# Two transformer blocks on 8 cores: the end of layer 0's attention reordered, early columns for its second norm, and layer 1's gate rows moved into layer 1's attention

## The chip, the cores and the metric

One Trainium2 chip, all of its 8 cores. The metric is the device time of one launch in microseconds (us), that of the slowest core. Before the change the median of 3 runs is 148.74 us (148.35 to 149.56).

## The reference

The input x is (2, 512, 144) in float32, with one conditioning row of 144 values for each of the two sequences. Two blocks follow each other. Each block computes `mod = silu(c) @ W + b` and splits it into six rows: shift, scale and gate of the attention, and shift, scale and gate of the feed-forward part.

```
h = norm(x) * (1 + scale_a) + shift_a
x = x + gate_a * (softmax(q k^T / 3) v) @ wo        # 16 heads of 9 features
h = norm(x) * (1 + scale_m) + shift_m
block 0: x = x + gate_m * (gelu(h @ fc1 + b) @ fc2 + b)      # 576 hidden features
block 1: x = x + gate_m * sum over the top 2 of 4 experts    # 576 hidden features each
```

There are four norms, numbered 0 to 3: norms 0 and 1 belong to block 0, norms 2 and 3 to block 1.

## The kernel before, in words

**Tiling.** Core c holds one sequence (c // 4) in full, as four tiles of 128 tokens, with its own tile first. Block 0 runs on all four tiles, since every core needs keys and values of the whole sequence. In block 1 each core computes queries, and all that follows the attention, for its own tile alone. No core talks to another.

**Engines.** Every engine has its own program, written out by hand, and they meet at semaphores. TensorE (PE) runs its instructions strictly in the order of the `tensor` function, so a wait for one of them holds up all that follow. VectorE (DVE) takes row maxima, moves small tiles and does the norms' statistics. ScalarE (ACT) does exponentials, GELU and most copies out of PSUM. GpSimd (POOL) splits operands into bf16 parts and multiplies weights by gate rows. SyncE (SP) issues all transfers but one at the start, in the order in which they are written.

**Modulation.** `columns(n)` (L632) computes shift and scale of norm n as columns: four multiplications with accumulation on DVE from `ada_m` and `ada_r`. `modulation(n)` (L643) folds them with the norm's weights into `ab_a` and `ab_b`. Before the change the columns of norms 1 and 2 are computed where they are needed, in the stages around the end of layer 0's attention. `gate_row(n)` (L876) computes one gate row, broadcast over the partitions, by four float32 matmul instructions: rows 0 and 1 (layer 0) early in layer 0's attention, rows 2 and 3 (layer 1) between `down(1)` and the first fc1 matmuls of layer 0's second half. ACT copies each to `gates`. POOL then multiplies `wo`, `w2` and `b2` by them.

**Attention.** Layer 0 has 32 units (4 query tiles times 8 pairs of heads), layer 1 has 8. For each unit PE computes scores twice. `for_max` (L938) puts queries on the partitions, DVE reduces them to row maxima (`row_max`, L652), POOL writes the maxima into the queries as two more features (`max_parts`, L280), PE transposes these queries (`less_queries`, L998), and DVE or ACT copies them out (`less_out`). `less_max` (L979) then computes the scores less the maximum with keys on the partitions, ACT takes the exponential (`exponential`, L450), and `group_outputs` (L1034) multiplies by the values. Two units make a group; four groups fill a query tile. `outputs_to_tokens` (L1053), `outputs` (L668), `tokens_to_heads` (L1063), `heads_out` (L472) and `project_heads` (L1085) bring a tile's output through transposes and the projection to the residual (L679). The loop at L1099 runs LAG = 4 steps past the last unit: in these steps PE has, interleaved, the last four `less_max`, four halves of groups, the third tile's transposes, and `transpose_z(1, 0)`, the transposes of norm 1's first half.

**After it**, PE has the last half groups, the first half's fc1 matmuls (`up_main_features`, `up_tail_features`) with the fourth tile's outputs between them, `down(0)` and `down(1)`, the second half's transposes and fc1, `down(2)`, `transpose_z(2, 0)`, `down(3)`, and layer 1's projections. `keep_warm` (L830) issues matmuls whose results nobody reads. In layer 1's attention there are 13 of them ahead of the `for_max` calls: two for each unit up to the fifth, one for each of the last three.

## Time and profile before

| | |
|---|---|
| median of 3 runs | 148.74 us (148.35 to 149.56) |
| the profiled execution's own time | 149.97 us |
| its span, slowest core (core 4) | 148.2 us |
| spans of the other cores | 145.7 to 146.5 us |
| PE busy | 127.9 us, 86% of the span |
| DVE busy | 102.6 us, 69% |
| ACT busy | 77.4 us, 52% |
| POOL busy | 71.4 us, 48% |
| share of the chain that ended last | PE 40%, POOL 21%, DVE 15%, issue 14% |

The span runs from the first to the last instruction of a core; the execution's own time lies 1.77 us above it. Shares of busy time are means over stages with different limits. Starts of the same instruction differ between cores by some tenths of a us, so where one stretch is followed closely, all rows come from one core. In the rows of a timeline the first number is the start, the second the time from the first to the last instruction of the row, both in us; then come engine, line, operation, output and input; square brackets give the idle time of the engine just before and what ended it.

### The profile page before, as it was taken

How to read it: one execution, taken by the hardware profiler on the slowest of the kernel's cores; microseconds unless marked ns; L12 is line 12 of the kernel's file. 1: busy time of each engine (PE TensorE's matmuls, PEld its weight loads, DVE VectorE, ACT ScalarE, POOL GpSimd, SP SyncE). 2: the span in 40 equal slices, each digit the busy share in tenths (PEclk: the TensorE clock that was granted, in tenths of full speed). 3: DMA queues.
4: the chain of work that ended last, by engine and by line, in shares of the span. 5: the costliest groups of instructions: out<-in, count | busy, mean ns of one | idle time of the engine just before them, and what ended most of it. 6: DMA issues, size and time to landing. Idle time of an engine off the chain costs nothing.

```text
span 148.2 us, 4554 instructions; the slowest of 8 cores (145.7 to 148.2 us)
## 1 busy us (share of the span) xinstructions
PE 127.9 (86%) x1541; PEld 78.8 (53%) x1547; DVE 102.6 (69%) x248; ACT 77.4 (52%) x116; POOL 71.4 (48%) x160
## 2 busy tenths in 40 slices
PE   5879988789999888888999999897987797688993
PEld 1245645445555554445567486744742355337982
DVE  0573878688899777878978288458439959535651
ACT  4513563778895766566777411821571578501510
POOL 7412676778877777776473022110501249910200
PEclk9999999999999999999999999996589999999999
DMA  3867999439800000000000000000000000000000
GB/s 77 181 198 202 242 226 186 125 111 98 322 7 4 4 0 7 0 2 4 0 4 4 0 0 0 9 0 0 0 0 0 4 0 4 0 0 0 7 0 20
DMA packets 5592, 7.59 MB, mean 51 GB/s; under 512 B 349, under 2 KB 4608, under 8 KB 5341
## 3 DMA queue, kind: packets, MB, share of 16 engines
q1 hardware_dynamic: 5427, 7.16, 20.6%
q8 instruction: 13, 0.21, 0.6%
q10 hardware_dynamic: 144, 0.15, 0.3%
q14 instruction: 8, 0.07, 0.2%
HBM read 7.24 MB, written 0.07 MB: 49 GB/s over the span
## 4 chain that ended last, share of the span: by engine, by line
PE 40%; POOL 21%; DVE 15%; issue 14%; ACT 3%; DMA 3%; POOLq 1%; DVEq 1%; ACTq 0%
POOL wR L269 5%; PE ps L1048 4%; DVE mx L661 4%; PE ps L1281 4%; POOL wR L271 4%; POOL w_rest L271 4%; PE ps L1169 3%; PE ps L1251 3%; PE ps L994 3%; DMA X<-in_x 3%; PE ps L976 2%; PE ps L858 2%; PE ps L1149 2%; PE ps L833 2%; PE ps L934 2%
## 5 line engine op out<-in xcount | busy, mean ns | idle before, releaser
L661 DVE TENSOR_REDUCE mx<-ps 128x2 f32<-128x1024 f32 x40 | 48.0, 1222 | 6.7 <-PE ps L976 6.1
L459 ACT ACTIVATE prob<-ps 128x1024 f32<-128x1024 f32 x40 | 40.3, 1024 | 11.1 <-PE ps L994 10.1
L1048 PE MATMUL ps<-prob,vS 128*32 128x128 f32 x640 | 25.4, 278 | 0.7 <-ACT prob L459 0.7
L833 PE MATMUL ps<-warm 128*128 128x512 bf16 x58 | 18.6, 430 | 3.4 <-DVE warm L683 1.6
L1048 PEld LDWEIGHTS ps<-prob,vS 128*32 128x32 f32 x640 | 15.2, 109 | 8.4 <-issue 7.0
L994 PE MATMUL ps<-qmT,kT 56*128 56x128 bf16 x320 | 16.5, 218 | 1.6 <-DVE qmT L666 0.8
L976 PE MATMUL ps<-kT,qT 54*128 54x512 bf16 x80 | 15.8, 383 | 1.6 <-ACT prob L459 1.1
L262 POOL TENSOR_TENSOR rstd<-ve,minus_half 128x2 f32<-128x2 f32 (+1 forms) x7 | 4.9, 697 | 20.4 <-DVE ve L578 20.4
L994 PEld LDWEIGHTS ps<-qmT,kT 56*128 56x128 bf16 x320 | 9.7, 94 | 8.8 <-issue 8.3
L286 POOL CAST qk<-mx 128x4 bf16<-128x4 f32 x20 | 4.0, 200 | 16.7 <-DVE mx L661 14.8
L833 PEld LDWEIGHTS ps<-warm 128*128 128x128 bf16 x64 | 6.1, 106 | 9.9 <-issue 7.4
L269 POOL TENSOR_SCALAR wR<-w_rest,cst 102x288 bf16<-102x288 f32 (+1 forms) x20 | 10.3, 516 | 1.9 <-POOL w_rest L271 1.7
L212 POOL CAST qk<-qk 128x432 bf16<-128x432 f32 (+2 forms) x8 | 4.0, 505 | 12.0 <-ACT qk L401 11.8
L301 POOL TENSOR_TENSOR w<-w,gates 128x288 f32<-128x288 f32 (+1 forms) x12 | 9.1, 789 | 0.0
L1030 PE MATMUL ps<-idb,qk 128*128 128x128 bf16 x40 | 5.6, 221 | 3.6 <-POOL qk L288 3.4
L401 ACT ACTIVATE qT<-ps 128x512 bf16<-128x512 bf16 (+1 forms) x8 | 5.6, 703 | 5.6 <-PE ps L907 3.2
L666 DVE COPY qmT<-ps 128x256 bf16<-128x256 bf16 x19 | 5.4, 285 | 4.4 <-PE ps L1030 4.4
L401 ACT ACTIVATE kT<-ps 128x1024 bf16<-128x1024 bf16 (+1 forms) x7 | 6.8, 967 | 3.3 <-PE ps L927 3.0
L407 ACT ACTIVATE hT<-ps,ab_b,ab_a 128x256 f32<-128x256 f32 (+1 forms) x7 | 3.7, 547 | 9.0 <-PE ps L841 5.2
L271 POOL TENSOR_TENSOR wR<-w_rest,wR 102x288 bf16<-102x288 f32 (+1 forms) x10 | 7.4, 744 | 1.5
L271 POOL TENSOR_TENSOR w_rest<-w_rest,wR 102x288 f32<-102x288 f32 (+1 forms) x10 | 7.3, 734 | 1.5
L976 PEld LDWEIGHTS ps<-kT,qT 54*128 54x128 bf16 x80 | 4.2, 93 | 7.0 <-issue 5.9
(148 smaller groups left out, 221.2 us busy)
## 6 DMA issues: line engine op xcount, KB each, us to landing
w<-in_w SPq DMA_DIRECT2D x1, 1296.0 KB, 20.9
w_m<-in_w SPq DMA_DIRECT2D x1, 1152.0 KB, 9.4
w_rest<-in_w_parts SPq DMA_DIRECT2D x1, 919.6 KB
ada_m<-in_ada_main SPq DMA_DIRECT2D x1, 435.0 KB
wq_m<-in_wqkv SPq DMA_DIRECT2D x2, 216.0 KB, 7.0
ada_r<-in_ada_tail SPq DMA_DIRECT2D x1, 346.6 KB
X<-in_x SPq DMA_DIRECT2D x2, 144.0 KB, 3.9
ada_g<-in_ada_gates SPq DMA_DIRECT2D x1, 288.0 KB
```

The lines of the kernel that those rows point to most:

```text
L269: pool.tensor_scalar(part, rest, less[0:RP, 2 + n:3 + n], 1.0, ALU.mult, ALU.mult).then_inc(s["w_split"], 1)
L271: pool.tensor_tensor(part if n else rest, rest, part, ALU.subtract).then_inc(s["w_split"], 1)
L301: pool.tensor_tensor(to, to, by, ALU.mult).then_inc(s["gated"], 1)
L401: act.activation(out_, in_, ACT.Copy).then_inc(sem_, 1)
L459: act.activation(prob[:, g % PROBS, 2 * pp:2 * pp + 2, :, :], ps[:, b:b + 2, :].rearrange("p b (c q) -> p b c q", c=T), ACT.Exp, scale=1.0 ...
L661: v.reduce_max(mx[:, j % 2, 2 * n:2 * n + 2], ps[:, b:b + 2, :], AX.X, negate=True).then_inc(q["mx"], 1)
L833: mm(ps[:, bank, :], warm[:, 0:P], warm[:, :], start=True, stop=True)
L976: last = mm(ps[:, b + hh, :], qT[rows, j % 2, n, :], kT[rows, n, :], start=True, stop=True)
L994: last = mm(ps[:, b + hh, c * P:(c + 1) * P], kT[rows, k % NPAIR, c * P:(c + 1) * P], qmT[rows, g % 2, pp, :], start=True, stop=True)
L1030: last = pe.transpose(psb[other_bank(l, 2 * g + 3)][:, pp * P:(pp + 1) * P], qk[:, 0, j, 4 * m + 2 * pp:4 * m + 2 * pp + 2, :], idb[:, :])
L1048: last = mm(ps[RG * h:RG * (h + 1), bank, x * P:(x + 1) * P], vS[:, c, x, h, y * RG:(y + 1) * RG], prob[:, g % PROBS, h, c, :], start=(y = ...
L1281: last = mm(to, hm1[r0:r1, m * P:(m + 1) * P], w2_1[r0:r1, m, :], start=(lo == e * HID), stop=(lo + r1 - r0 == hi))
```

## The change

1. In the transfers, the part of `ada_m` and `ada_r` for norm 1 has its own two transfers with a semaphore of their own, ahead of the gate weights. The rest (norms 2 and 3) stays where both stood.
2. DVE computes `columns(1)` and `modulation(1)` at the start, right after norm 0's tails, in place of after the last `less_out` of layer 0.
3. The last four steps of layer 0's attention are written out on PE. The last four `less_max` stand in two adjacent pairs, the last `less_queries` writes to another bank (5, not 7) and waits for an exponential in place of `outputs`, and the third tile's `tokens_to_heads` and the norm's transposes stand after all `less_max`.
4. The copy of the third tile's heads out of PSUM goes from ACT, between two exponentials, to DVE; DVE's `normalise_parts(1, 0)` goes behind the last `less_out`.
5. `gate_row(2)` and `gate_row(3)` go from layer 0's feed-forward part into layer 1's attention, after `for_max` of units 1 and 2, into bank 7. ACT copies both at once. The first `less_queries` of layer 1 waits for that copy. POOL's `gate_proj(1)` goes behind layer 1's four `max_parts`.
6. The `keep_warm` matmuls of layer 1's attention go from (2, 2, 2, 2, 2, 1, 1, 1) to (2, 1, 0, 0, 1, 1, 1, 1).

```diff
@@ -71,8 +71,8 @@
...
 V0_BANK = (4, 5)
-GATE_BANK, GATE_COL = (6, 6, 1, 1), (0, D, 0, D)
-LAST_BANK = 1
+GATE_BANK, GATE_COL = (6, 6, 7, 7), (0, D, 0, D)
+LAST_BANK, LAST_LESS_BANK = 1, 5
 PROJ_BANK = ((6, 7, 6, 6), (7,))
...
@@ -100,6 +100,8 @@
...
+    if l == 0 and i == NU[0] + 1:
+        return LAST_LESS_BANK
     w = (i - LAG - 3) // NPAIR
...
@@ -231,13 +233,15 @@
...
                 sp.dma_start(w_tail[r:r + RG, 0:3 * D], w_tails[:, 0:3 * D]).then_inc(s["wt0_in"], 16)
+            sp.dma_start(ada_m[:, 1, :, :], ada_main[:, 1, :, :]).then_inc(s["ada1_in"], 16)
+            sp.dma_start(ada_r[:, 1, :, :], ada_tail[:, 1, :, :]).then_inc(s["ada1_in"], 16)
             sp.dma_start(ada_g[:, :], ada_gates[0:P, :]).then_inc(s["adag_in"], 16)
...
             sp.dma_start(wo_t[:, :, :], wo_tails.rearrange("l p f -> p l f")).then_inc(s["wo_in"], 16)
-            sp.dma_start(ada_m[:, 1:, :, :], ada_main[:, 1:, :, :]).then_inc(s["ada1_in"], 16)
-            sp.dma_start(ada_r[:, 1:, :, :], ada_tail[:, 1:, :, :]).then_inc(s["ada1_in"], 16)
+            sp.dma_start(ada_m[:, 2:, :, :], ada_main[:, 2:, :, :]).then_inc(s["ada2_in"], 16)
+            sp.dma_start(ada_r[:, 2:, :, :], ada_tail[:, 2:, :, :]).then_inc(s["ada2_in"], 16)
             for r in (0, RG):
...
@@ -370,15 +374,14 @@
...
             rstd_of(1, 1)
-            gate_proj(1)
             for u in range(U):
...
                 max_parts(1, n)
+            gate_proj(1)
             pool.wait_ge(s["w2e_in"], 32)
-            pool.wait_ge(s["gates_a"], 4)
             for m in range(2):
...
@@ -509,7 +512,7 @@
...
                     queries_out(0, 3, 0, 4, 6, 5, SU)
-                if k in (13, 21, 29):
+                if k in (13, 21):
                     heads_out(k // NPAIR - 1)
...
@@ -527,9 +530,7 @@
...
             gelu_out(0)
-            gate_out(2)
             modulate(1, 1)
-            gate_out(3)
             gelu_out(1)
...
@@ -547,6 +548,8 @@
...
             keys_half_out(1, 1)
+            act.wait_ge(s["gate_mm"], 4)
+            copy(gates[:, 2:4, :], ps[:, GATE_BANK[2], 0:2 * D].rearrange("p (n d) -> p n d", n=2), s["gates_a"])
             less_out(0)
...
@@ -631,7 +634,7 @@
...
-                v.wait_ge(s["ada1_in" if n else "ada0_in"], 32)
+                v.wait_ge(s[("ada0_in", "ada1_in", "ada2_in", "ada2_in")[n]], 32)
                 v.wait_ge(s["cols_0"], 1)
...
@@ -694,6 +697,8 @@
...
             tails(0, 1)
+            columns(1)
+            modulation(1)
...
@@ -720,11 +725,11 @@
...
             normalise(1, 0)
-            normalise_parts(1, 0)
             outputs(0, 2, 3, pv_bank(0, 2 * NHG))
             less_out(0, NGRP[0] - 1)
-            columns(1)
-            modulation(1)
+            normalise_parts(1, 0)
+            v.wait_ge(s["heads_tr"], 3)
+            v.tensor_copy(oT[:, :, 2 * P:3 * P], ps[0:GD, PROJ_BANK[0][2], 0:2 * P].rearrange("p (k s) -> p k s", k=2)).then_inc(s["oT_ev"], 1)
             modulated_parts(1, 0)
...
@@ -882,6 +887,8 @@
...
                     pe.wait_ge(s["gates_a"], 1)
+                elif n == 2:
+                    pe.wait_ge(a[1]["q_ev"], 2)
                 to, cs = ps[:, GATE_BANK[n], GATE_COL[n]:GATE_COL[n] + D], slice(n * D, (n + 1) * D)
...
@@ -1012,6 +1019,8 @@
...
                             pe.wait_ge(q["os_ev"], w + 1)
+                        elif g == NGRP[0] - 1:
+                            pe.wait_ge(q["ex"], NU[0] - LAG)
                         elif g % NHG == 3:
...
@@ -1024,6 +1033,7 @@
...
                     pe.wait_ge(q["q_ev"], 2)
+                    pe.wait_ge(s["gates_a"], 3)
                 else:
...
@@ -1096,9 +1106,8 @@
...
             values(1)
-            for i in range(NU[0] + LAG):
-                if i < NU[0]:
-                    for_max(0, i, 1 if 1 <= i <= LAG + 2 else 0)
+            for i in range(NU[0]):
+                for_max(0, i, 1 if 1 <= i <= LAG + 2 else 0)
                 if i == 0:
...
@@ -1122,9 +1131,9 @@
...
                     group_outputs(0, *divmod(i - LAG - 3, 2))
-                if i in (16, 24, 32):
+                if i in (16, 24):
                     outputs_to_tokens(0, i // NPAIR - 2)
-                if i in (18, 26, 34):
+                if i in (18, 26):
                     tokens_to_heads(i // NPAIR - 2)
...
@@ -1136,11 +1145,20 @@
...
                     less_max(0, i - LAG)
-                if i % 2 and 0 <= (i - 3) // 2 < NGRP[0]:
+                if i % 2 and i >= 3:
                     less_queries(0, (i - 3) // 2)
-                if i == NU[0] + 2:
-                    pe.wait_ge(a[0]["ex"], NU[0] - LAG)
-                    transpose_z(1, 0)
+            group_outputs(0, NGRP[0] - 4, 1)
+            outputs_to_tokens(0, 2)
+            less_max(0, NU[0] - 4)
+            less_max(0, NU[0] - 3)
+            group_outputs(0, NGRP[0] - 3, 0)
+            less_queries(0, NGRP[0] - 1)
+            group_outputs(0, NGRP[0] - 3, 1)
+            less_max(0, NU[0] - 2)
+            less_max(0, NU[0] - 1)
+            tokens_to_heads(2)
+            transpose_z(1, 0)
+            group_outputs(0, NGRP[0] - 2, 0)
...
@@ -1192,16 +1210,12 @@
...
                 down(t)
-            gate_row(2)
             transpose_z(1, 1)
-            pe.wait_ge(s["gates_a"], 3)
-            gate_row(3)
             pe.wait_ge(ln[1]["h"], 2)
...
             up_tail_features(1)
-            pe.wait_ge(s["gates_a"], 4)
             down(TU)
...
@@ -1227,7 +1241,9 @@
...
                 if i < NU[1]:
-                    for_max(1, i, 2 if i <= LAG else 1)
+                    for_max(1, i, (2, 1, 0, 0, 1, 1, 1, 1)[i])
+                if i in (1, 2):
+                    gate_row(1 + i)
                 if i >= LAG + 3:
...
```

## Rows read from the trace of the kernel before

**Rows 1.** Spans and mean granted clock of two cores.
```profile
core 2: 146.5 us, clock 0.997
core 4: 148.2 us, clock 0.977
```
**Rows 2.** Stretches, cores 0 and 4: busy PE, PEld, DVE, ACT, POOL; granted clock; DMA.
```profile
75.00:83.00 8.00, 7.73 (x106) 5.25 (x106) 5.93 (x18) 4.71 (x7) 3.12 (x5) 1.00 0.01 2
98.00:110.00 12.00, 9.21 (x72) 4.48 (x70) 8.60 (x20) 6.43 (x14) 2.58 (x6) 1.00 0.00 0
...
98.00:110.00 12.00, 10.14 (x60) 6.21 (x62) 6.62 (x19) 6.31 (x14) 3.05 (x6) 0.72 0.00 0
```
**Rows 3.** Timeline of core 0, end of layer 0's attention, PE.
```profile
78.30 1.08 PE L1048 MATMUL ps<-prob,vS 128*32 128x128 f32 x32
...
81.80 0.29 PE L1074 MATMUL ps<-cst,o_tok 128*108 128x128 f32 x1 [0.27 <-DVE o_tok L676]
```
**Rows 4.** Timeline of core 0, the same stretch, ACT (the last exponential) and DVE.
```profile
77.02 1.02 ACT L459 ACTIVATE prob<-ps 128x1024 f32<-128x1024 f32 x1 [0.47 <-PE ps L994]
...
74.36 0.35 DVE L640 SCALAR_TENSOR_TENSOR ada_m<-ada_m,silu_row 128x145 f32<-128x145 f32 x1
...
77.38 0.54 DVE L617 TENSOR_SCALAR hR_parts<-ps,ab_a,ab_b 102x256 bf16<-102x256 f32 x1 [0.18 <-DVE ab_b L650]
...
80.87 0.26 DVE L674 RECIPROCAL rc<-ps 128x16 f32<-128x16 f32 x1
```
**Rows 5.** Timeline of core 0, layer 0's feed-forward part, PE.
```profile
86.91 0.41 PE L886 MATMUL ps<-ada_g,cb_m 128*128 128x144 f32 x2
...
88.54 0.48 PE L886 MATMUL ps<-ada_g,cb_m 128*128 128x144 f32 x2 [0.20 <-issue]
...
89.39 2.57 PE L1149 MATMUL ps<-hT,w_m 128*128 128x256 f32 x10
91.90 0.84 PE L1151 MATMUL ps<-hR_parts,wR 102*128 102x256 bf16 x5
...
94.47 0.27 PE L841 MATMUL ps<-cst,z 128*128 128x128 f32 x1
...
94.90 1.15 PE L1169 MATMUL ps<-w,hm 128*128 128x144 f32 x8
```
**Rows 6.** Timeline of core 0, the same part, DVE.
```profile
88.46 0.54 DVE L617 TENSOR_SCALAR hR_parts<-ps,ab_a,ab_b 102x256 bf16<-102x256 f32 x1 [0.15 <-PE ps L848]
...
90.56 0.48 DVE L630 SCALAR_TENSOR_TENSOR hR_parts<-hR_parts,cst,hR 102x256 bf16<-102x256 bf16 x1
...
93.77 0.62 DVE L593 TENSOR_SCALAR z<-X,mv,rstd 128x144 f32<-128x144 f32 x2 [0.95 <-POOL rstd L262]
```
**Rows 7.** Timeline of core 0, layer 1's attention, DVE and POOL.
```profile
108.44 5.89 DVE L661 TENSOR_REDUCE mx<-ps 128x2 f32<-128x1024 f32 x5 [1.17 <-PE ps L976]
...
111.28 0.22 POOL L288 TENSOR_TENSOR qk<-mx,qk 128x4 bf16<-128x4 f32 x1
118.93 1.55 POOL L301 TENSOR_TENSOR b_row<-b_row,gates 128x288 f32<-128x288 f32 x2
...
130.47 0.55 POOL L262 TENSOR_TENSOR rstd<-ve,minus_half 128x1 f32<-128x1 f32 x1 [2.92 <-DVE ve L578]
```
**Rows 8.** Timeline of core 4, the start, DVE (norm 0's columns first) and SP.
```profile
8.76 0.30 DVE L640 SCALAR_TENSOR_TENSOR ada_m<-ada_m,silu_row 128x145 f32<-128x145 f32 x1
10.19 0.16 DVE L650 TENSOR_TENSOR ab_b<-ab_p,cols 128x2 f32<-128x2 f32 x1
...
14.00 0.40 DVE L212 CAST qk<-qk 128x144 bf16<-128x144 f32 x1 [2.35 <-ACT qk L401]
...
4.56 0.42 SPq L234 DMA_DIRECT2D ada_g<-in_ada_gates  x1
```
**Rows 9.** From issue to landing, core 4: query weights, then tail weights.
```profile
DMA to landing us min/median/max: 5.4/7.0/8.7
DMA to landing us min/median/max: 4.6/4.8/8.2
```

More of the change, by code:

```diff
@@ L184, in two_blocks @@
         psb = [ps[:, n, :].bitcast(bf16) for n in range(8)]
-        NAMES = """x_in0 x_in1 consts_in ada0_in ada1_in adag_in wq_in wq1_in wt0_in wt1_in wf_in wt2_in w1_in w2_in
+        NAMES = """x_in0 x_in1 consts_in ada0_in ada1_in ada2_in adag_in wq_in wq1_in wt0_in wt1_in wf_in wt2_in w1_in w2_in
         wo_in we_in w2e_in out_done
```

## The prediction

> **What bounds the kernel now.** I read the cores first. The profiled execution took 149.97 us, 1.77 above the 148.2 us span of core 4, and core 4 is an exception: its granted clock is 0.977, and the next core needs 146.5 [rows 1]. The table of stretches shows where: from 98 to 110 us core 4 was granted 0.72 of full clock, core 0 all of it, and for the same work PE is busy 10.14 us there, 9.21 on core 0 [rows 2]. Without that stretch the execution would have taken about 146.5 + 1.77 = 148.3, next to the lowest of the three runs (148.35). The median, 148.74, lies between that and the profiled run. So I price the change on core 0, whose clock is whole, and take the sum from both times.
>
> Next the timelines, stage by stage. At the end of layer 0's attention PE is the bound: from 75 to 83 us it is busy 7.73 of 8 us [rows 2], and its one visible wait of size is 0.27 us, for the fourth tile's `o_tok` [rows 3]. In layer 0's feed-forward part PE is full too, but DVE walks just behind it with the norms. In the first half of layer 1's attention DVE is the bound: five row maxima take 5.89 us without a gap [rows 7]. The reader should see that each part of the change takes work from one engine, and that what it gives depends on which engine ends last in that stage.
>
> **The exponentials back to back.** The last one ends at 77.02 + 1.02 = 78.04 [rows 4], and the two last half groups, the first work that needs it, start at 78.30 [rows 3]. PE was busy up to there. The new order issues the same matmuls between 72 and 79 us, so although ACT should finish about 1 us earlier, PE reaches 78.30 with the same work behind it. I count 0 for the exponentials themselves. The bounds are 0.15 us lost (a new wait of the last `less_max` for an exponential) and the 0.27 us that PE idles from 75 to 83 (8 less 7.73), gained. The waits that the change takes out (`outputs` ahead of the last `less_queries`) are of that size.
>
> **The norm's columns.** On DVE they fill most of the time from 74.36 to 77.38 [rows 4], 3.0 us. Without them `hR_parts` can start as soon as the transposes and the new 0.4 us copy of the third tile's heads are done, some 1.2 to 1.7 us earlier. What waits for DVE here? The fc1 tail matmuls do not, they come after 82 us. The fourth tile's reciprocal does: it starts at 80.87 behind the tail parts, the residual and the sums [rows 4]. Its input, transposed behind the first two fc1 pairs, I put 0.25 us before, by the 0.27 us that PE waits for its result [rows 3]. With DVE free that wait goes down to nothing or nearly so. Gain: 0.26 us at the fourth tile's residual. All the rest of the 3 us is off the path, since PE stands next in line.
>
> What they cost at their new place: norm 0's columns and modulation take 8.76 to 10.35, 1.6 us [rows 8]. DVE is idle for 2.35 us ahead of 14.00 there, waiting for ACT [rows 8]. So it ends at about 11.65 + 1.65 = 13.3, covered by 0.7 us, if the transfer has landed by about 12.3. The two new transfers take the slots from 4.56 us on [rows 8], 0.5 us each. By the two groups of transfers issued just before (5.4 and 4.8 us) [rows 9] they land at 10 to 10.6. I take 0. The other end is the longest latency in those rows, 8.7 us: 5.0 + 8.7 = 13.7, which ends the columns at 15.3, 1.3 us too late. The Trainium skill (DMA: Bandwidth & Descriptors, Queues, rings and completion order) says that each DMA engine takes the descriptors of one ring in ring order; by it 260 KB placed ahead of the gate weights also arrive ahead of them, and the sum stays. For SP it is two more issues, about 1 us, and whatever stands behind them lands that much later; the first of it are the gate weights, whose first reader, gate row 0, stands on PE behind the scores of unit 1, and so behind the splits of 14.00 and later. I count nothing for it; the bound is that 1 us.
>
> **The gate rows out of the feed-forward part.** PE works on the second from 88.54 to 89.39, 0.85 us [rows 5]; the first, at 86.91, is alike. Both: 1.7 us of PE. Take them out, and follow both engines. PE: the transposes of norm 1's second half wait for DVE's z, so of the first row only a small part is gained; then `hT` is ready about 0.5 us earlier, and the ten fc1 matmuls start at 88.45 in place of 89.39. They end at 91.0, and the tail matmuls start there and not at 91.90 [rows 5], as the tail parts end at 91.04 less 0.26 [rows 6]. So PE is 0.9 us ahead, and `down(2)` ends at 93.55. DVE: its chain from 88.46 (`hR_parts`, which waits for the last of its own `z`) over 91.04 to the z of norm 2 at 93.77 [rows 6] has lost nothing but the 0.26 us from above. The first tile's z is ready at 93.77 + 0.31 - 0.26 = 93.8, the second's at 94.15; with 0.15 us to PE and 0.2 us for its two transposes (four take from 94.47 to 94.90), they end at 94.5, and `down(3)` starts there and not at 94.90 [rows 5]. **That is a gain of 0.40 us in all, the 0.26 included.** The other 1.3 us of the gate rows become PE's wait for DVE. From `down(3)` on everything depends on PE, and the 0.40 us carries through.
>
> **The gate rows in layer 1's attention.** They add 1.7 us to PE ahead of `for_max` of unit 3, and the keep-warm matmuls that go (six, 0.27 us each by the difference of the starts) take away 1.6. DVE's maxima follow each other every 1.16 us [rows 7]; unit 3's is due at 108.44 + 3.5 = 111.9 and its scores would be there at 111.3. The new wait of the first `less_queries`, for ACT's copy at about 111.6, stands beside the old one, for POOL at 111.28 + 0.22 and on PE at 111.75 [rows 7]: nothing, at most 0.3. Behind it on PE stands only unit 4's `for_max`, due at 113.1. `gate_proj(1)` puts two instructions, no larger than the 0.78 us ones beside it, onto POOL's queue; that queue is idle for 2.92 us before the last norm's `rstd` [rows 7], so 1.6 us are covered.
>
> **Sum.** 0 + 0.26 + 0.14 + 0 = 0.40 us. The profiled execution would take 149.57, the one without the slow stretch 147.9, the median 148.74 - 0.40 = 148.3.
>
> **Rivals.** (a) *PE stays the bound everywhere.* If DVE's chain in the feed-forward part moves up with PE, all 1.7 us and the 0.27 of the wait count: 148.74 - 1.95 = 146.8. For it: PE has 40% of the chain that ended last, and no gap around the gate rows. Against it: what DVE waits for in that chain is its own z, by way of PE's transposes (0.15 us), and POOL's `rstd` (0.95 us) [rows 6], never a matmul behind a gate row. (b) *The transfer is late.* One mechanism, slower: DVE waits in `columns(1)` ahead of the first splits, which the row maxima and all else follow. It decides from a landing of 12.3 us on; with the longest latency of rows 9 it costs 0.8 to 1.3 us, less 0.4: 149.1 to 149.6. Against it: the neighbours' median. (c) *The clock falls more often.* Core 4 shows the price: its span is 1.7 us over the next core's [rows 1]. The changed kernel has more waits on PE at 87 to 95 us, and fewer keep-warm matmuls. A second fall, where PE is full, would cost from that up to 12 x 0.28 = 3.4 us, the full-clock time that core 4 lost there [rows 2]: 148.3 + 1.7 to 3.4, or 150.0 to 151.7. The level that core 4 dropped to is half, 1.2 GHz, in a stretch in which PE has nothing to do for 2.8 of 12 us even on core 0 [rows 2]. The Trainium skill (TensorE: Matmul & The Clock Gate, What's actually happening) says that the throttled state is the default and activity releases it, which speaks against taking keep-warm matmuls out. Against it here: gate-row matmuls take their place. (d) *Nothing is gained*: the 0.40 is lost again in the new waits: 148.7.
>
> **Chances.** Forecast 0.5, (a) 0.18, (b) 0.1, (c) 0.07, (d) 0.15. The range reaches from (a)'s end to (b)'s: 146.9 to 149.6. It takes in the scatter of three runs, 0.8 us above and 0.4 below. About 1% (1.5 us) is what can be told from no change: faster by that means under 147.25, which is (a) and little of the forecast, 0.2; slower means over 150.2, most of (c), 0.07; the rest, 0.73, is within.
>
> **What would show it.** Right: the last exponential ends about 1 us earlier and the last half groups start within 0.2 us of 78.3; PE has a new wait of about 0.4 us for `z` before `transpose_z(2, 0)`; `down(3)` starts 0.4 us earlier; the row maxima of layer 1 are unbroken; DVE starts its first split at 13.5 to 14.0. Wrong: `down(3)` over 1 us earlier (a), a wait of DVE for a transfer before 14 us (b), a core with a lower clock at 87 to 95 us (c), or a gap in the row maxima for the gate rows.

## The result, and the profile after

The changed kernel takes 155.07 us, the median of 4 runs (154.11 to 156.09). The kernel before took 149.15 beside it (148.35 to 149.7, 4 runs). The ratio is 1.0402, 95% interval 1.0314 to 1.049: slower by 4%, outside the predicted range and on the side that I gave 7%. In some executions of most kernels the cores of a whole die are at a lower clock, and medians and counts below leave these out (among them one of break_wait, 156.76 us, and the profiled one of warm_wait, 153.39).

The profiled execution of the changed kernel took 154.11 us. Its cores come first, as in [rows 1] (span and mean granted clock):

```profile
core 0: 151.3 us, clock 0.964
core 1: 151.7 us, clock 0.955
...
core 4: 151.1 us, clock 0.966
...
core 6: 152.2 us, clock 0.955
```

The spans of all eight lie between 151.1 and 152.2, so no single core is to blame, and none has its whole clock. In all 32 executions of a core (4 runs, 8 cores) the mean clock is under 0.98. Before the change one core in eight looked like that [rows 1].

**Up to 108 us the change does what it says, and a little more.** The timeline of core 0, after; ACT's exponentials and the third tile's reciprocal on DVE, then PE in the feed-forward part:

```profile
72.48 4.00 ACT L462 ACTIVATE prob<-ps 128x1024 f32<-128x1024 f32 x4 [0.55 <-PE ps L1001]
...
71.42 0.59 DVE L596 TENSOR_SCALAR z<-X,mv,rstd 128x128 f32<-128x128 f32 x2
72.16 0.26 DVE L677 RECIPROCAL rc<-ps 128x16 f32<-128x16 f32 x1 [0.15 <-PE ps L1070]
...
77.59 1.08 PE L1058 MATMUL ps<-prob,vS 128*32 128x128 f32 x32
...
93.44 0.30 PE L846 MATMUL ps<-cst,z 128*128 128x128 f32 x1 [0.39 <-DVE z L596]
...
93.99 1.22 PE L1187 MATMUL ps<-w,hm 128*128 128x144 f32 x8
...
107.59 6.91 DVE L664 TENSOR_REDUCE mx<-ps 128x2 f32<-128x1024 f32 x6 [1.17 <-PE ps L983]
```

In a line with several instructions (x4) the second number runs from the start of the first to the end of the last. The last exponential ends at 76.48 and not at 78.04 [rows 4]. PE has the new wait of 0.39 us for `z`, `down(3)` starts at 93.99 and not at 94.90 [rows 5], and the row maxima of layer 1 start 0.85 us earlier than in [rows 7] and follow each other without a gap. Part of these 0.85 us is no gain: on this core DVE's first split started 0.28 us earlier than before, and such starts differ between cores and executions by up to 1 us. That leaves 0.57 us. Its largest part, 0.4 to 0.5 us, is in a place where I had counted nothing. It is read from the same stretch of the kernel before, DVE:

```profile
71.79 0.59 DVE L593 TENSOR_SCALAR z<-X,mv,rstd 128x128 f32<-128x128 f32 x2
72.30 0.76 DVE L607 TENSOR_SCALAR z<-X,mv,rstd 128x96 f32<-128x96 f32 x2
```

Before, the reciprocal of the third tile stood on DVE behind these two `z` of the tail parts, and started at 72.97. The change puts `normalise_parts(1, 0)` behind `outputs(0, 2, 3)`. The reciprocal follows the first two `z`, after 0.15 us for PE's transpose, at 72.16: 0.67 us of `z` gone and 0.15 of waiting new, 0.52 us. This is read from the rows; no run has this part alone.

**From 118 us on it is lost, many times over.** POOL, DVE and PE of core 0, after:

```profile
117.95 0.49 POOL L305 TENSOR_TENSOR wo_m<-wo_m,gates 108x144 f32<-108x144 f32 x1
118.40 0.48 POOL L305 TENSOR_TENSOR wo_t<-wo_t,gates 37x144 f32<-37x144 f32 x1
118.85 1.54 POOL L305 TENSOR_TENSOR b_row<-b_row,gates 128x288 f32<-128x288 f32 x2
120.36 6.81 POOL L305 TENSOR_TENSOR w<-w,gates 128x288 f32<-128x288 f32 x9
...
119.67 7.67 DVE L643 SCALAR_TENSOR_TENSOR ada_m<-ada_m,silu_row 128x145 f32<-128x145 f32 x1
...
127.27 0.30 DVE L643 SCALAR_TENSOR_TENSOR ada_m<-ada_m,silu_row 128x145 f32<-128x145 f32 x1
...
128.58 0.26 DVE L677 RECIPROCAL rc<-ps 128x16 f32<-128x16 f32 x1
...
124.68 0.81 PE L838 MATMUL ps<-warm 128*128 128x512 bf16 x3
129.51 0.43 PE L1084 MATMUL ps<-cst,o_tok 128*108 128x128 f32 x1 [4.02 <-DVE o_tok L679]
...
130.94 0.82 PE L1089 MATMUL ps<-wo_m,oT 108*128 108x144 f32 x2
```

The product of `columns(3)` that takes 0.30 us with DVE undisturbed takes 7.67. It ends 0.17 us after POOL's stream does (120.36 + 6.81 = 127.17). I call this the lockout below. The reciprocal of layer 1's last heads stands behind it, and PE, which before waited 0.39 us for `o_tok`, waits 4.02. In the kernel before the same two engines, on the same core:

```profile
120.64 0.77 DVE L640 SCALAR_TENSOR_TENSOR ada_m<-ada_m,silu_row 128x145 f32<-128x145 f32 x1
...
121.34 0.89 DVE L640 SCALAR_TENSOR_TENSOR ada_m<-ada_m,silu_row 128x145 f32<-128x145 f32 x1
...
120.44 7.10 POOL L301 TENSOR_TENSOR w<-w,gates 128x288 f32<-128x288 f32 x9
...
126.84 0.29 PE L1074 MATMUL ps<-cst,o_tok 128*108 128x128 f32 x1 [0.39 <-DVE o_tok L676]
```

There each product waited for about one instruction of POOL and then had its turn. The Trainium skill (SBUF — State Buffer, Who interferes with whom) says that a DVE instruction with two SBUF inputs and a GpSimd instruction that reads SBUF exclude each other for a whole instruction. The rows of before agree (0.89 us for a product of 0.30). Those of after go beyond it: the block lasts through ten of POOL's instructions (one of `b_row`, nine of `w`), and there the measurement decides.

The clock is read from a table of stretches (columns as in [rows 2]), first core 4, then core 0:

```profile
110.00:114.00 4.00, 3.46 (x21) 1.37 (x20) 3.71 (x4) 1.66 (x3) 0.84 (x4) 0.72 0.00 0
114.00:118.00 4.00, 3.56 (x52) 1.87 (x51) 3.59 (x4) 2.26 (x4) 0.42 (x2) 0.85 0.02 4
...
122.00:127.00 5.00, 2.14 (x37) 1.30 (x37) 5.00 (x1) 2.38 (x4) 5.00 (x7) 0.97 0.00 0
127.00:129.00 2.00, 0.00 (x0) 0.00 (x0) 1.69 (x13) 0.00 (x0) 0.17 (x1) 0.50 0.00 0
129.00:132.00 3.00, 2.49 (x7) 1.35 (x8) 0.68 (x2) 0.00 (x0) 0.00 (x0) 0.50 0.00 0
132.00:136.00 4.00, 4.00 (x11) 1.49 (x11) 1.54 (x6) 0.00 (x0) 0.55 (x1) 0.50 0.00 0
136.00:140.00 4.00, 3.84 (x28) 2.86 (x27) 1.66 (x5) 0.46 (x1) 0.00 (x0) 0.88 0.00 0
```

There are two falls to half clock, 1.2 GHz. One lies at 110 to 120 us, in layer 1's attention, on six of the eight cores. The other begins within PE's long wait or right behind it, on all eight. On core 0 it begins at about 126.7 us, inside the wait, and lasts to about 137. So there are three suspects: the two products of `gate_proj(1)`, the six keep-warm matmuls that are gone, and the clock behind the wait.

### The profile page after: what moved, and what is told of

It is laid out like the page before. It is cut to its first block, busy times and chain, and to the rows that moved or that the text cites. A ratio compares the mean times of both kernels' runs of the same rounds, so it can differ in the third digit from the quotient of the medians.

```text
span 152.2 us, 4546 instructions; the slowest of 8 cores (151.1 to 152.2 us)
## 1 busy us (share of the span) xinstructions
PE 129.9 (85%) x1541; PEld 78.7 (52%) x1541; DVE 106.0 (70%) x249; ACT 76.9 (51%) x114; POOL 70.6 (46%) x160
## 3 DMA queue, kind: packets, MB, share of 16 engines
HBM read 7.24 MB, written 0.07 MB: 48 GB/s over the span
## 4 chain that ended last, share of the span: by engine, by line
PE 38%; DVE 22%; POOL 21%; issue 13%; DMA 2%; ACT 1%; POOLq 1%; DVEq 1%; ACTq 0%
PE ps L1058 5%; PE ps L838 5%; DVE ada_m L643 5%; POOL wR L273 5%; DVE mx L664 4%; PE ps L1001 4%; PE ps L1297 3%; POOL wR L275 3%; POOL w_rest L275 3%; PE ps L1267 3%; PE ps L983 3%; DMA X<-in_x 2%; PE ps L1167 2%; POOL qk L290 2%; DVE sp_v L216 1%
## 5 line engine op out<-in xcount | busy, mean ns | idle before, releaser
L1058 PE MATMUL ps<-prob,vS 128*32 128x128 f32 x640 | 26.0, 285 | 0.7 <-ACT prob L462 0.7
L838 PE MATMUL ps<-warm 128*128 128x512 bf16 x58 | 20.4, 465 | 2.9 <-DVE warm L686 1.6
L1058 PEld LDWEIGHTS ps<-prob,vS 128*32 128x32 f32 x640 | 15.7, 111 | 8.7 <-issue 7.8
L1001 PE MATMUL ps<-qmT,kT 56*128 56x128 bf16 x320 | 17.2, 227 | 1.2 <-DVE qmT L669 0.5
L1001 PEld LDWEIGHTS ps<-qmT,kT 56*128 56x128 bf16 x320 | 10.3, 97 | 8.7 <-issue 8.2
L410 ACT ACTIVATE hT<-ps,ab_b,ab_a 128x256 f32<-128x256 f32 (+1 forms) x7 | 3.7, 550 | 17.5 <-PE ps L846 13.4
L643 DVE SCALAR_TENSOR_TENSOR ada_m<-ada_m,silu_row 128x145 f32<-128x145 f32 x8 | 8.3, 1076 | 0.0
```

The lines of the kernel that those rows point to most:

```text
L643: v.scalar_tensor_tensor(col, col, 1.0, silu_row[0:r, :], ALU.mult, ALU.mult, accum_out=cols[0:r, n, k, m:m + 1]).then_inc(s["cols_v"], 1)
L838: mm(ps[:, bank, :], warm[:, 0:P], warm[:, :], start=True, stop=True)
L1001: last = mm(ps[:, b + hh, c * P:(c + 1) * P], kT[rows, k % NPAIR, c * P:(c + 1) * P], qmT[rows, g % 2, pp, :], start=True, stop=True)
L1058: last = mm(ps[RG * h:RG * (h + 1), bank, x * P:(x + 1) * P], vS[:, c, x, h, y * RG:(y + 1) * RG], prob[:, g % PROBS, h, c, :], start=(y = ...
```

## How the stages are compared

DVE's timeline has marks that every kernel shares: the first split (13 us), the reciprocals of the third and fourth tile (72 and 80), `z` of norm 2's second half (98), the first row maximum of layer 1 (108), the last reciprocal (125), the end of the span. On a core with its whole clock the second and the fourth stage repeat to 0.02 us, the third and the fifth to 0.12 and 0.05, the first to 0.15. They show where each kernel differs (us; a range is over cores; where a core's clock fell within a stage, that stage of that core is left out):

| | 13 to 72 | 72 to 80 | 80 to 98 | 98 to 108 | 108 to 125 | 125 to end |
|---|---|---|---|---|---|---|
| before, full clock | 59.4 to 59.5 | 7.90 | 17.70 to 17.78 | 9.79 | 17.47 | 20.2 |
| after | 59.0 | 7.89 | 17.63 to 17.76 | 9.79 | 20.99 to 22.22 | 21.6 to 22.7 |
| proj_gap, full clock | 59.0 | 7.89 | 17.65 to 17.75 | 9.79 | 17.37 | 20.2 |
| no_gate_move, full clock | 59.0 | 7.89 | 17.74 to 17.79 | 9.79 | 17.48 | 20.2 |
| cols_early, full clock | 59.0 | 7.89 | 17.28 to 17.40 | 9.79 | 17.37 | 20.2 |

These kernels were timed several times, each with the kernel before beside it on the same chip. "Low" counts the executions of a core with a mean clock under 0.98. The last column is the median span of those over 0.993. Runs that the table doesn't list were made once or twice, and their times are those of single executions.

| | us | ratio, 95% interval | low | span at full clock |
|---|---|---|---|---|
| before, beside proj_gap, cols_early and no_gate_move (149.15 beside after, 148.96 beside cand, 148.71 beside the other three) | 148.61 | 1 | 12 of 176 | 145.7 |
| after | 155.07 | 1.0402 (1.0314 to 1.049) | 32 of 32 | none |
| proj_gap | 151.06 | 1.0154 (1.0103 to 1.0205) | 23 of 48 | 145.4 |
| cols_early | 149.58 | 1.0063 (1.0017 to 1.0108) | 14 of 48 | 144.8 |
| no_gate_move | 148.67 | 0.9979 (0.9934 to 1.0024) | 5 of 64 | 145.3 |
| before_less_warm | 151.04 | 1.015 (1.0102 to 1.0198) | 27 of 32 | none |
| gate_full_warm | 149.28 | 1.0024 (0.9986 to 1.0062) | 2 of 56 | 146.0 |
| best | 149.21 | 1.001 (0.9972 to 1.0049) | 10 of 80 | 145.4 |
| cand | 149.0 | 1.0012 (0.9972 to 1.0052) | 5 of 56 | 145.3 |

## Experiments on the lockout

**proj_gap**: the changed kernel with `gate_proj(1)` one place earlier, so that `max_parts(1, 3)` stands between it and the stream.

```
-            for n in range(NHG):
+            for n in range(NHG - 1):
                 max_parts(1, n)
             gate_proj(1)
+            max_parts(1, NHG - 1)
```

> The changed kernel with gate_proj(1) between the third and the fourth max_parts of layer 1, where POOL waits 2.3 us for a row maximum. POOL's long stream then starts right behind the last max_parts, as in the kernel before, and meets DVE's first product of columns(3) at the same place in it. Lockout theory: that product takes about 0.8 us, PE's wait of 4 us goes, no core's clock falls more than before; 147.7 to 148.6, ratio 0.990 to 0.997. Rival (the stream locks DVE out whatever its phase, because gates and columns are now both early): 154 to 156 again.

The first product takes 0.39 to 0.93 us on all eight cores. More than half of the loss is gone: 151.06 us in place of 155.07. I had expected all of it to go (147.7 to 148.6). The place of the two products right ahead of the stream is the cause of the lockout, and something else is left (below). `max_parts(1, 3)` waits for its row maximum, so that POOL also idles there, 1.40 us on core 5. The run doesn't say whether the gap or the instructions behind it end the lockout.

**before_shift2**, **before_shift1** and **before_rows**: the kernel before, with products on a scratch tile ahead of the stream and nothing else changed. First two over all 128 partitions, then one; then two of the shapes of `gate_proj`.

```
                 max_parts(1, n)
+            for n in range(2):          # before_shift1: range(1)
+                pool.tensor_tensor(junk[:, n, 0:144], gates[:, 0, 0:144], gates[:, 1, 0:144], ALU.mult).then_inc(s["junk_p"], 1)
...
+            pool.tensor_tensor(junk[0:GD, 0, :], gates[0:GD, 0, :], gates[0:GD, 1, :], ALU.mult).then_inc(s["junk_p"], 1)    # before_rows
+            pool.tensor_tensor(junk[0:GL, 1, :], gates[0:GL, 0, :], gates[0:GL, 1, :], ALU.mult).then_inc(s["junk_p"], 1)    # before_rows
```

> The kernel before with one addition: POOL gets two products of 128x144 values ahead of the b2 and w2 gate products, the size of what gate_proj(1) put there; their results are read by nobody. Lockout theory: DVE's two-input products in columns(3) get a turn or not depending on how they meet POOL's unbroken stream of two-input products; with the stream begun about 1 us earlier and DVE's first product falling elsewhere in it, the first product takes 6 to 8 us instead of 0.77, the reciprocal of layer 1 comes some 2.5 us later, and the time is 152 to 155. Rival (it is something else of the change: the gate rows' place, the transfers, the clock alone): first product 0.8 us, time 148.3 to 149.8.

> The kernel before with two POOL products ahead of the b2 and w2 products, as before_shift2, but over 108 and 37 partitions as gate_proj(1) has them. If the lockout of DVE needs a product over fewer than 128 partitions right ahead of the stream, DVE's first product of columns(3) takes 6 to 8 us and the time is 152 to 155. Rival (it needs gate_proj's own tiles, the missing wait for gates_a, or another instant): 0.8 to 0.9 us as in before_shift2, 148 to 149.5.

> The kernel before with one more product on POOL, over all 128 partitions on a scratch tile, 144 numbers wide as those of before_row37 and before_row108, at the same place. Theory 1 (the partition count of the product is what sets the lockout up): first product of columns(3) under 1 us on every core, time 148 to 149. Rival (one added instruction does it and two do not, whatever their width): first product 6.5 to 7.7 us, time 153 to 154.

With two products over 128 partitions the first product took 0.90 to 0.92 us (148.03 us in all), with one 0.45 or 0.46 (148.69). The first of these went against my theory, that the phase of the stream decides. So the lockout comes neither from more work nor from the shift of the stream. With 108 and 37 partitions (GD and GL) it was there at once, 7.66 to 7.68 us, on all eight cores, and the time 153.99. None of the rest of the change is needed for it.

**before_row37**, **before_row108**, **before_row64**: one such product alone.

```
+            pool.tensor_tensor(junk[0:GL, 0, :], gates[0:GL, 0, :], gates[0:GL, 1, :], ALU.mult).then_inc(s["junk_p"], 1)   # GL = 37; or GD = 108; or 64
```

> The kernel before with one more product on POOL, over 37 partitions on a scratch tile, ahead of the scaling of b2 and w2. It tells whether the narrower of gate_proj's two products sets up the lockout of VectorE. Theory 1 (a product over few partitions ahead of the stream is what does it): first product of columns(3) 6.5 to 7.7 us on every core, the profiled time 153 to 154. Rival (it takes the 108-partition one, or both): first product under 1 us, time 148 to 149.

> The kernel before with one more product on POOL, over 108 partitions on a scratch tile, ahead of the scaling of b2 and w2. Theory 1 (any product over fewer than 128 partitions ahead of the stream sets the lockout up): first product of columns(3) 6.5 to 7.7 us, time 153 to 154. Rival (only the one of 37 partitions does, or it takes two instructions that differ): first product under 1 us, time 148 to 149.

> The kernel before with one more product on POOL, over 64 partitions, 144 numbers wide, at the same place. Theory 1 (any product over fewer than 128 partitions sets the lockout up): first product of columns(3) 6.5 to 7.7 us on every core, time 153 to 154. Rival (only counts that are no multiple of 32 do, as 37 and 108): first product under 1 us, time 148 to 149.

Each does it alone, on all eight cores: 7.22 to 7.24 us for 37 partitions (154.48 us in all), 7.22 to 7.25 for 108 (153.72), 7.21 to 7.23 for 64 (154.91). The timelines of core 0, before_row37 and then before_shift1, differ in the partition count of one instruction:

```profile
120.22 0.48 POOL L381 TENSOR_TENSOR junk<-gates 37x144 f32<-37x144 f32 x1
120.67 1.55 POOL L302 TENSOR_TENSOR b_row<-b_row,gates 128x288 f32<-128x288 f32 x2
122.18 6.80 POOL L302 TENSOR_TENSOR w<-w,gates 128x288 f32<-128x288 f32 x9
...
121.93 7.22 DVE L642 SCALAR_TENSOR_TENSOR ada_m<-ada_m,silu_row 128x145 f32<-128x145 f32 x1
```
```profile
118.90 0.49 POOL L382 TENSOR_TENSOR junk<-gates 128x144 f32<-128x144 f32 x1
119.35 1.55 POOL L302 TENSOR_TENSOR b_row<-b_row,gates 128x288 f32<-128x288 f32 x2
120.87 7.08 POOL L302 TENSOR_TENSOR w<-w,gates 128x288 f32<-128x288 f32 x9
...
120.61 0.46 DVE L643 SCALAR_TENSOR_TENSOR ada_m<-ada_m,silu_row 128x145 f32<-128x145 f32 x1
```

The reader should see that DVE's product begins 1.7 us after the scratch product in both, while `b_row` is running, that the scratch product takes the same 0.48 us, and that POOL's nine instructions on `w` take 6.80 us when they are never interrupted and 7.08 when DVE gets in.

**break_wait** and **drain**: the changed kernel with POOL waiting for its own last instruction, once behind `gate_proj(1)`, or ahead of each pair of `w2`.

```
             gate_proj(1)
+            pool.wait_ge(s["gated"], GATED_WO1)                # break_wait
             pool.wait_ge(s["w2e_in"], 32)
...
             for m in range(0, NM1, 2):
+                pool.wait_ge(s["gated"], GATED_B2 + m // 2)    # drain
```

> The changed kernel with one wait on POOL behind gate_proj(1), for gate_proj's own two products to have finished, ahead of the scaling of b2. Theory 1 (the two products are still running when the stream's first instruction is issued, and it is the unbroken stream from them on that VectorE can't enter): the wait puts a gap between them and the stream, the first product of columns(3) is under 1 us, the time 150 to 151 as in proj_gap. Rival (the products leave a state behind that a gap of a fraction of a us doesn't end): first product still 6.5 us or more, time 153 to 156.

> The changed kernel with POOL waiting ahead of each pair of w2's products for the instruction before it to have finished, so that its stream has nine gaps. Theory 1 (VectorE stays locked out only while POOL's next product is issued before the last has ended): the first product of columns(3) ends at a gap, in 3 us or less, PE idles under 1 us before layer 1's projections, time 150 to 151. Rival (once set up, the lockout holds to the stream's end whatever the gaps): first product 6.5 us or more, time 153 to 156.

In break_wait the gap is 0.20 us, and it is enough: POOL, then DVE, core 0.

```profile
120.12 0.48 POOL L305 TENSOR_TENSOR wo_t<-wo_t,gates 37x144 f32<-37x144 f32 x1
120.81 1.55 POOL L305 TENSOR_TENSOR b_row<-b_row,gates 128x288 f32<-128x288 f32 x2 [0.20 <-POOL wo_t L305]
...
123.23 0.79 DVE L644 SCALAR_TENSOR_TENSOR ada_m<-ada_m,silu_row 128x145 f32<-128x145 f32 x1
```

All eight cores show 0.39 to 0.79 us, and the time is 150.42, near proj_gap's. In drain, where `b_row` still follows without a gap and only the nine products on `w` have gaps, the first product takes 0.30 to 0.93 us and the time is 150.11, but POOL's nine instructions take 8.51 in place of 6.81. So a lockout that could have set in with the unbroken pair of `b_row` ended by the first gap, or didn't reach this product. Both runs agree with a lockout that lives only in an unbroken stream of POOL that begins with a product over fewer than 128 partitions. What inside the chip does this I can't say from outside.

**warm_wait**: the changed kernel, lockout untouched, with PE's wait behind it filled. It splits the loss into the wait and the clock behind it.

```
-            keep_warm(3, 3)
+            keep_warm(3, 19)
```

> The changed kernel with 19 keep-warm matmuls in place of 3 where PE waits for columns(3) to be done ahead of layer 1's projections, some 3.5 us of work in a wait of 4 us. VectorE's lockout is untouched: first product 6.5 us or more. Theory 1 (about half of the loss behind the wait is the clock, 2.5 us on core 0): no core falls to half clock at 127 to 138 us, spans 148.5 to 149.5 where layer 1's attention kept its clock, time 151 to 152.5. Rival (the clock is a small part): spans 150.5 to 152, time 153 to 154.5.

PE of core 0, and the cores:

```profile
124.96 4.05 PE L838 MATMUL ps<-warm 128*128 128x512 bf16 x18
129.60 0.29 PE L1084 MATMUL ps<-cst,o_tok 128*108 128x128 f32 x1 [0.59 <-DVE o_tok L679]
...
130.78 0.48 PE L1089 MATMUL ps<-wo_m,oT 108*128 108x144 f32 x2 [0.35 <-DVE oT L745]
```
```profile
core 0: 148.8 us, clock 0.999
...
core 2: 151.5 us, clock 0.966
...
core 6: 148.7 us, clock 0.999
```

The first product still takes 7.69 us on core 0, and the last reciprocal is as late (21.02 us behind the row maxima; 20.99 in the changed kernel). But none of the four cores that kept their clock in layer 1's attention (0, 1, 3 and 6) falls in the wait or behind it, and from the reciprocal to the end it takes 20.13 us on core 0, not 22.72. So on core 0 the late reciprocal costs 21.0 - 17.5 = 3.5 us and the half clock behind it 2.6. Cores 2, 4, 5 and 7 fell in layer 1's attention all the same (0.50 to 0.61 at 112 to 120 us), and as the slowest core counts, the two executions took 153.39 and 154.12. The expected 151 to 152.5 was missed for that reason, the expected share of the clock not.

## Experiments on the clock in layer 1's attention

**before_less_warm**: the kernel before, with the keep-warm matmuls of the changed kernel in layer 1's attention and nothing else. **gate_full_warm**: proj_gap with those of the kernel before, by the reverse of this line.

```
-                    for_max(1, i, 2 if i <= LAG else 1)
+                    for_max(1, i, (2, 1, 0, 0, 1, 1, 1, 1)[i])
```

> The kernel before with the keep-warm matmuls of layer 1's attention cut to (2, 1, 0, 0, 1, 1, 1, 1) and nothing else. If the missing keep-warm matmuls let the clock fall, four to seven of ten core executions have a mean clock under 0.98 (before: 17 of 200), their spans are 2 to 3 us over the others, and the median is 150 to 152. Rival (what lets it fall are the gate rows, or the timing of the earlier stages): under 15% of core executions, median 148.6 to 149.4. Spans at full clock stay at 145.7, as DVE sets the pace there.

> The changed kernel with gate_proj(1) in the gap (as proj_gap) and all 13 keep-warm matmuls of layer 1's attention back, beside the gate rows. If the cut of the keep-warm matmuls lets the clock fall: under 15% of core executions below 0.98, full-clock spans 145.4 to 146.0 (PE reaches the scores of unit 3 up to 0.5 us late), median 148.3 to 149. Rival (the place of the gate rows lets it fall, for lack of them in the feed-forward part or by their kind): 30% or more below 0.98, median 150 to 151.5.

Taking six keep-warm matmuls out costs 1.5% by itself and gives low clocks to 27 of 32 executions of a core, where 7 of 184 had them in the kernel before beside it. Core 0 of before_less_warm:

```profile
110.00:114.00 4.00, 2.37 (x17) 0.78 (x16) 3.99 (x4) 1.30 (x2) 0.83 (x4) 0.85 0.00 0
114.00:118.00 4.00, 4.00 (x38) 1.72 (x40) 2.92 (x4) 2.15 (x3) 0.41 (x2) 0.50 0.01 4
118.00:122.00 4.00, 3.99 (x88) 2.41 (x80) 1.47 (x4) 2.38 (x3) 2.77 (x6) 0.80 0.00 0
```

PE is busy 2.37 of the first 4 us (3.00 in the kernel before, on the same core), then the clock halves, and from then on PE is full and the rest waits for it: the fall turns an engine with slack into the bound. With the gate rows in their place (proj_gap) 23 of 48 are low, so they make up for a part of it. In proj_gap a fall makes the 17.37 us from the row maxima to the last reciprocal 19.2 to 20.4, so it costs 1.8 to 3.0 us a core. With gate rows and all keep-warm matmuls (gate_full_warm) only 2 of 56 are low, but PE is late for the scores: DVE waits 0.24 and 0.52 us within the row maxima, the same stage takes 18.28 us, and the full-clock span goes from 145.4 to 146.0. What is won on one side is paid on the other; 149.28 us is no gain.

Not every fall lies in layer 1's attention. PE and the clock in proj_gap, core 4, in the middle of layer 0's attention:

```profile
44.93 0.27 PE L1041 MATMUL ps<-idb,qk 128*128 128x128 bf16 x2 [2.83 <-issue]
```
```profile
40.00:45.00 5.00, 2.17 (x54) 1.46 (x52) 2.52 (x3) 3.01 (x4) 3.85 (x10) 1.00 0.41 164
45.00:50.00 5.00, 5.00 (x68) 2.57 (x70) 3.60 (x6) 1.55 (x2) 3.03 (x8) 0.66 0.01 3
```

At 43 to 45 us PE stands still on some cores of every kernel, for up to 2.83 us, and the profile shows nothing that it waits for ("issue"). On 19 of 80 profiled cores of the changed kernel and its variants the clock fell behind it (4 of 8 in proj_gap, 4 in best, none in after and cols_early), and on 5 of 64 of the kernel before and its variants. In proj_gap it made the first stage 60.0 to 61.4 us in place of 59.0, and the two slowest cores (149.3 and 149.2 us) have both falls. So a part of what proj_gap still loses isn't due to the keep-warm matmuls. Where PE's pause comes from, and whether the change makes the fall behind it more frequent, no run tests.

**no_gate_move**: the changed kernel without its moved gate rows, `gate_proj(1)` and keep-warm matmuls.

```
+            gate_proj(1)            # ahead of the loops over rstd_of(2, u), as before
-            gate_proj(1)
...
-                    for_max(1, i, (2, 1, 0, 0, 1, 1, 1, 1)[i])
-                if i in (1, 2):
-                    gate_row(1 + i)
+                    for_max(1, i, 2 if i <= LAG else 1)
```

> The changed kernel with its parts 5 and 6 undone: gate rows 2 and 3, gate_proj(1) and the keep-warm matmuls stand as in the kernel before; the early columns of norm 1, the split transfers and the written-out end of layer 0's attention stay. My sum: 0.26 us gained at the fourth tile's residual and nothing more, 148.3 to 148.9. Rival (the written-out end gives more than I counted, as the trace after hints with 0.7 us at the last half groups): 147.8 to 148.3. If it is at 151 or more, the loss is not in part 5.

148.67 us, ratio 0.9979 with 1 inside the interval: the whole loss belongs to the parts that move the gate rows and `gate_proj(1)` and cut the keep-warm matmuls. What is left of the change is worth 0.4 us at full clock, the whole of it between 13 and 72 us by the marks. The 0.26 us that I expected at the fourth tile's residual (72 to 80) aren't there.

**cols_early**, **best** and **cand**: can anything be made of it? `columns(2)` right behind `last_outputs(0)`, and `columns(3)` in the old place of `columns(2)`, ahead of POOL's stream. (In the edit, `columns(3)` takes the place of `columns(2)` three lines further down.) cols_early is the changed kernel with that, best is no_gate_move with that, cand is cols_early with 2, 2, 0, 0, 2, 2, 1, 1 keep-warm matmuls.

```
             last_outputs(0)
+            columns(2)
+            modulation(2)
...
-            columns(2)
+            columns(3)
...
-            modulation(2)
+            modulation(3)
...
-            columns(3)
-            modulation(3)
```

> The changed kernel with columns(2) and modulation(2) in DVE's idle 1.8 us behind the last heads of layer 0, and columns(3) and modulation(3) where columns(2) stood; DVE has no two-input product beside POOL's stream any more. Lockout theory: the reciprocal of layer 1 starts right after its transposes, PE's wait goes to 0.4 us, time 147.5 to 148.6. Rival (PE's wait comes from something else than the columns): 153 to 156.

> The changed kernel with parts 5 and 6 undone, and columns(2) and (3) moved to DVE's idle times as in cols_early. It has no two-input product of DVE beside POOL's long stream, and all keep-warm matmuls. Full-clock spans 144.8 to 145.3, as few low-clock cores as before (under 15%), median 147.6 to 148.3, ratio 0.991 to 0.997. Rival (the columns of norm 3 gone from layer 1's attention give nothing without the gate rows gone too): as no_gate_move, 0.998.

> This is the kernel of cols_early (the change, with the columns of norms 2 and 3 computed ahead of POOL's last stream) with keep-warm matmuls of layer 1's attention at 2, 2, 0, 0, 2, 2, 1, 1 in place of 2, 1, 0, 0, 1, 1, 1, 1. Theory 1 (the clock falls in layer 1's attention because PE has too little work between scores there): cores under 0.98 fall from 31 of 80 to about 10 to 20 in 80, and with the stream's lockout out of the way the cores at full clock keep a median span of 144.9 to 145.2 us (cols_early 144.8), so the median time comes to 148.0 to 149.0. Rival (the keep-warm matmuls cost what they give back, as in gate_full_warm): full-clock span 145.6 or more and no gain over cols_early. Rival (clock falls elsewhere as well): the count of low cores stays at 30 of 80 and the time at 150.

At full clock cols_early is the fastest of all, 144.8 us: the lockout finds nothing to lock out, and the stage from 80 to 98 us loses another 0.4. But best, with the gate rows back in the feed-forward part, has 17.70 to 17.78 us in that stage. So moving the columns pays there only while the gate rows are gone. And cols_early keeps the falls of the clock (14 of 48): at 149.58 us it is 0.6% over the kernel before, clear of the interval, where I had expected 147.5 to 148.6. best was to have 147.6 to 148.3 and has 149.21, with 10 of 80 low against 7 of 184 in the kernel before beside it; the slowest core of its profiled execution (core 0, 148.0 us) is 2.7 us late by a fall behind the pause at 44 us. cand has few low (5 of 56) and pays for that with 17.65 in place of 17.37 us before the last reciprocal, and 145.3 at full clock; its 149.0 us are those of the kernel before beside it (148.96). None of the three has a gain that can be measured, and I found no version that beats the kernel before.

## Why the prediction was wrong, point by point

- **The exponentials back to back, counted 0.** On core 0 ACT is 1.3 us earlier once the different start is taken off, PE did not wait. But the half groups did not stay within 0.2 us of 78.3: at 77.59 they are 0.43 earlier after that correction. The step held that PE is the bound from 75 us on and that only work added or taken there counts. By the rows the bound at 72 us was DVE, with two `z` of the tail parts in front of a reciprocal. I had [rows 4] from 74 us on, and priced the part of the diff that moves `normalise_parts` only by what comes behind it. A term of about -0.45 was missing (59.4 to 59.5 became 59.0).
- **The norm's columns off DVE, counted 0.26 us.** 72 to 80 us took 7.90 and takes 7.89: nothing. PE's pause at the fourth tile's `o_tok` did shrink, from 0.27 to 0.17, but DVE waits 0.26 for PE's transpose ahead of the reciprocal. Counted from the half groups on core 0, the reciprocal comes 2.46 us behind them and not 2.57: that is 0.11 of the 0.26, since the transpose sets the time once the columns are gone. And the written-out order takes 0.10 back, as the half groups come 5.43 us behind the third tile's reciprocal and not 5.33. At the new place the columns cost nothing, as predicted: they follow norm 0's at 10.73, and the first split comes 8.97 or 8.98 us after DVE's first statistics of x, in both kernels. Rival (b) did not occur.
- **Gate rows out of the feed-forward part, counted 0.14.** 17.77 became 17.75 on six cores and 17.64 on two: 0.02 or 0.13. PE's time becomes waits for DVE and ACT, as I had it (0.39 us for `z` at `transpose_z(2, 0)`), but of the 0.09 us by which `down(3)` gains on the reciprocal on core 0, 0.02 are left at norm 2's second half. Rival (a) fell with it.
- **Gate rows in layer 1's attention, counted 0, "at most 0.3".** This failed as rival (c)'s mechanism, in a place 20 us later than I had put it. I took the six keep-warm matmuls as time only, and as replaced by the gate rows. before_less_warm shows what they hold up (27 of 32 low without them), and proj_gap that gate rows replace only a part of it (23 of 48, on another chip). (c)'s price, 150.0 to 151.7, fits before_less_warm, 151.04. For proj_gap, 151.06, the fit is in part luck, as falls at 45 us are in it that I hadn't thought of. Its chance of 0.07 did not fit. The rule of the Trainium skill that I quoted with it (TensorE: Matmul & The Clock Gate, What's actually happening: the throttled state is the default and activity releases it) spoke against exactly this edit, and before_less_warm agrees with it.
- **`gate_proj(1)`, counted 0.** This is the step that cost most: the term was 0, and with the half clock behind it it measured 6.1 us on core 0. I asked whether POOL had the time, which it did (2.92 us idle, later), and not whom the stream behind it disturbs. [rows 7] had POOL's stream and the trace had DVE's products at 0.77 to 0.90 us in place of 0.30 beside it: the two engines were known to be in each other's way. That they were one product over fewer partitions away from 7.67 us the trace of before did not show. All the signs that I had named for right or wrong lie in layer 1's row maxima or ahead of them, and on core 0 the whole loss lies behind them.
- **The sum.** On core 0, against before: -0.5 us up to the third tile, 0 to the fourth, -0.02 in the feed-forward part, +3.5 by the late reciprocal, +2.5 by the half clock behind it, -0.3 by its earlier start: 5.2, and the spans differ by 151.3 - 146.1 = 5.2. On the six cores whose clock fell in the attention already, the lockout hides most of that fall: the stage takes 21.6 to 22.2 us there, 0.6 to 1.2 over core 0, where the fall alone costs 1.8 to 3.0 (proj_gap).

## What to carry to other kernels

When an instruction moves in a queue, look at what stands right behind it and which engine runs beside that, not only at whether the queue has time. Count keep-warm matmuls as what they hold up, priced by the stretch at half clock, before they are taken out as idle work. And when a whole stage is late by more than its own waits, look at the granted clock behind the longest wait: here it made 3.5 us into 6.1.

## What the runs showed of the hardware

- A POOL product with two SBUF inputs over 37, 64 or 108 partitions, followed without a gap by a stream of such products over 128, kept a two-input product of DVE from finishing until the whole stream was over: 7.2 to 7.7 us in place of 0.5 to 0.9, and from 5.8 us on where it started later in the stream. With 128 partitions in the first product (one or two of them) it did not occur, nor with a gap of 0.20 us, nor with a gap of 1.40 us and a pair of small POOL instructions between. Other widths, counts and streams were not tried.
- Within a locked stream POOL's nine instructions took 6.80 us. With DVE getting in they took 7.08, and with a wait ahead of each 8.51.
- In an idle stretch of 4.0 us on PE (125.5 to 129.5) the clock fell to 1.2 GHz at about 126.7 and was back at about 137, some 7 us into PE's work. Filled with sixteen more keep-warm matmuls, the same stretch and what follows it had full clock on the same core.
- At 43 to 45 us PE paused for up to 2.83 us on some cores of every kernel, with nothing in the profile that it waited for, and behind pauses of 1.44 to 2.83 us some cores, not all, went to half clock for some us.
- The marks of a stage repeat to 0.02 us in two of the stages and to 0.15 in the others, between cores, chips and kernels, while whole times scatter by 1.5. Differences of some tenths are to be had from them, and not from the times.
